# Expert bias of a capacity mixture: one bf16 product of three rows in place of one fp32 product of one row

**Profiler page.** The page is one execution under the profiler, slowest core; times in us unless marked ns, Lnnn a source line. Parts: engine busy times, 40 slices in busy tenths (PEclk is TensorE's granted clock), DMA queues, the critical chain, the costliest instruction groups (busy, mean ns, idle before and its releaser), DMA issues.

```text
span 953.5 us, 13463 instructions
## 1 busy us (share of the span) xinstructions
PE 782.0 (82%) x4216; PEld 587.8 (62%) x4216; DVE 630.0 (66%) x1698; ACT 335.5 (35%) x622; POOL 283.1 (30%) x284
## 2 busy tenths in 40 slices
PE   7787998975888777579992899978999988779992
PEld 6555666653356656379972777645666665479971
DVE  3578889866997666365637746548657555666646
ACT  2322221225653662135540553313233221225530
POOL 1038113160001556614561101226000333304550
PEclk9899999997999999789995999989999999989995
DMA  9619950000001002247426000051000111214427
GB/s 281 121 61 374 345 185 0 1 1 1 0 1 34 1 0 82 97 117 251 135 79 220 1 1 1 1 162 49 1 1 1 44 46 45 89 51 142 133 85 257
DMA packets 55474, 83.30 MB, mean 87 GB/s; under 512 B 14688, under 2 KB 44384, under 8 KB 55136
## 3 DMA queue, kind: packets, MB, share of 16 engines
q1 hardware_dynamic: 48496, 63.52, 21.3%
q0 software_dynamic: 6912, 18.95, 5.6%
HBM read 61.41 MB, written 37.95 MB: 104 GB/s over the span
## 4 chain that ended last, share of the span: by engine, by line
PE 51%; DVE 24%; ACT 8%; issue 7%; DVEq 6%; DMA 2%; POOL 1%; another core or an unknown queue 0%; SPq 0%; ACTq 0%; POOLq 0%
PE sh L700 14%; PE ob L700 11%; PE sh L1076 6%; PE ob L1076 6%; PE pt L668 4%; DVE sm L1796 2%; DVE work L1800 2%; DVE work L1788 2%; DVE mx L1786 2%; ACT work L1337 2%; DVEq L1785 2%; PE pt L700 2%; DVE x L2038 2%; PE pt L1068 2%; PE sh L1095 2%
## 5 line engine op out<-in xcount | busy, mean ns | idle before, releaser
L700 PE MATMUL sh<-area,xnT 128*128 128x512 f32 (+1 forms) x384 | 140.6, 517 | 7.7 <-issue 5.2
L533 POOL TENSOR_TENSOR rstd<-var,minush 128x4 f32<-128x4 f32 (+1 forms) x29 | 30.6, 1056 | 317.8 <-DVE var L1659 317.8
L700 PE MATMUL ob<-area,work 128*128 128x256 f32 x512 | 118.0, 384 | 7.6 <-ACT work L1274 7.6
L700 PEld LDWEIGHTS ob<-area,work 128*128 128x128 f32 x512 | 97.5, 192 | 34.1 <-issue 20.6
L597 POOL DMA_INDIRECT yt<-xn,work x80 | 76.9, 962 | 120.0 <-ACT xn L1518 88.6
L700 PEld LDWEIGHTS sh<-area,xnT 128*128 128x128 f32 x384 | 65.6, 204 | 61.2 <-issue 58.0
L1337 ACT ACTIVATE work<-work 128x1024 f32<-128x1024 f32 x32 | 33.8, 1058 | 174.9 <-DVE work L1788 94.9
L588 POOL DMA_INDIRECT xg<-area,dest x64 | 63.1, 986 | 70.3 <-DVE dest L2030 52.7
L668 PE MATMUL pt<-ident,work 128*128 128x128 f32 (+1 forms) x292 | 40.8, 278 | 27.1 <-DVE work L1800 11.8
L668 PEld LDWEIGHTS pt<-ident,work 128*128 128x128 f32 (+1 forms) x292 | 32.8, 139 | 35.1 <-issue 16.0
L700 PE MATMUL ob<-area 128*128 128x256 f32 (+1 forms) x152 | 40.5, 421 | 16.7 <-issue 7.1
(11 more groups left out here) (298 smaller groups left out, 1656.6 us busy)
## 6 DMA issues: line engine op xcount, KB each, us to landing
work<-xg SPq DMA_DIRECT2D x80, 129.0 KB
area<-in_L_ffn_w SPq DMA_DIRECT2D x4, 2048.0 KB, 12.7
area<-yt SPq DMA_DIRECT2D x8, 1024.0 KB, 9.1
area<-in_L_xattn_Wq SPq DMA_DIRECT2D x2, 1024.0 KB, 9.8
x<-in_x SPq DMA_DIRECT2D x1, 2048.0 KB, 15.4
area<-in_L_xattn_Wo SPq DMA_DIRECT2D x2, 1024.0 KB, 16.1
area<-in_L_xattn_Wkv SPq DMA_DIRECT2D x2, 1024.0 KB
out<-x SPq DMA_DIRECT2D x4, 512.0 KB, 2.9
```

The source lines that it names most:

```text
L533: pool.tensor_tensor(rstd[:, n], var[:, n], minush[:, n], ALU.pow).then_inc(given, 1)
L700: mm = pe.matmul(o, a, b, start=(k == 0), stop=(k == len(lhs) - 1))
```

**Starting point.**

- median of three runs: 952.01 us
- profiled execution, its own time: 955.21 us
- its span, first to last instruction: 953.5 us
- PE busy: 782.0 us, 82%
- DVE busy: 630.0 us, 66%
- chain that ended last: PE 51%, DVE 24%, ACT 8%, issue 7%, DVEq 6%
- mean granted clock of TensorE: 0.932

**Task.**

```python
logits = hs @ w_gate
probs = softmax(logits, axis=1)
best = argmax(probs, axis=1)
mask = one_hot(best, E)
gate = sum(probs * mask, axis=1)
locations = cumsum(mask, axis=0) - 1
mask = mask * (locations < C)
...
expert_out = dispatched @ w_expert + b_expert
combined = combine.reshape(-1, E * C) @ expert_out
```

**Change tried.** It makes three bf16 rows that add up to the fp32 bias, and adds them by one bf16 product over 96 rows. `bias_parts`, new on VectorE, runs once, in stage 3, between `shared_sums` and the loop over pairs. It clears a bf16 tile of 256 columns that lies on `bo0`, and writes into row 0 the bias rounded to bf16, into row 32 what the rounding of row 0 left, and into row 64 what was left after both; the other rows stay 0. A semaphore says when it is done, and PE waits for it before stage 5. The third product of each tile is then `onesb[0:96, :]` by `be2_parts[0:96, :]`.

```diff
+        be2_parts = bo0[:, 0:D // 2].bitcast(BF16)
...
+        bias_split = sem("bias_split")
...
             pe.wait_ge(pt_moved, start_of("pt", 5) + PRE["pt"][5])
+            pe.wait_ge(bias_split, 1)
             for b in straight:
                 router(5, b, 1, NE, 2)
                 for pair in range(2):
@@
                         mm = product(ob[slot][:, q * D:(q + 1) * D],
-                                     [T(5, b)[:, k, j * P:(j + 1) * P] for k in range(KD)] + [ones[0:1, :]],
-                                     [wexp[:, k * D:(k + 1) * D] for k in range(KD)] + [be2[0:1, :]])
+                                     [T(5, b)[:, k, j * P:(j + 1) * P] for k in range(KD)] + [onesb[0:96, :]],
+                                     [wexp[:, k * D:(k + 1) * D] for k in range(KD)] + [be2_parts[0:96, :]])
@@
+            def bias_parts():
+
+                dve.memset(be2_parts[:, :], 0.0)
+                for r, before in ((0, 0), (32, 1), (64, 2)):
+                    row, part = be2[r:r + 1, :], be2_parts[r:r + 1, :]
+                    for _ in range(before):
+                        dve.drain()
+                        dve.tensor_copy(part, row)
+                        dve.drain()
+                        dve.tensor_tensor(row, row, part, ALU.subtract)
+                    dve.drain()
+                    ins = dve.tensor_copy(part, row)
+                ins.then_inc(bias_split, 1)
@@
                 if stage == 7:
                     for q, (dst, src) in enumerate(split7):
                         dve.wait_ge(w_hi, q + 1)
                         dve.tensor_tensor(dst[1], src, dst[0].bitcast(F32), ALU.subtract).then_inc(w_lo, 1)
+                else:
+                    bias_parts()
 
                 for i in range(NPAIR + 2):
```

**Forecast.** PE was taken to bound stage 5, through which the chain of waits runs. A gain of 8.8 us there less 2.4 for the split is 6.4, so 945.6 us against a median of 952.0; range 942.5 to 950.5.

**After the run.** The kernel now needs 1.2% less time.

| | before | after |
|---|---|---|
| median of nine runs each | 954.45 us | 942.88 us |
| lowest and highest | 944.97, 959.11 | 937.32, 945.50 |
| profiled execution, its own time | 955.21 us | 944.81 us |
| its span | 953.5 us | 943.1 us |
| PE busy | 782.0 us, 82% | 776.1 us, 82% |

The ratio of the times is 0.9881, with a 95% interval of 0.9843 to 0.9918: the change is 11.4 us faster at the middle (1 less 0.9881, times 954.45), between 7.8 and 15.0. The spans of the two profiled executions differ by 10.4. The time lies in the forecast's range, 2.7 us under the forecast itself (945.6) and 0.4 over the range's low end. The ratio is less kind to it: the change is 1.2% faster, where within 1% had a chance of 0.90. The time is inside the range even so because the median of the kernel before is 2.4 us higher over nine runs than over the three that the forecast counted from.

What follows compares the result with a forecast made beforehand.

Steps and rivals of the forecast that it cites:

- The gain of stage 5: Cheaper bias products on PE shorten stage 5 by 8.8 us: 8.4 from seven pairs of tiles, 0.44 from the eighth.
- the upper bound of the pair: On PE in stage 5, with no edge left, a pair of tiles takes 2.05 in place of 3.35 us, 1.30 saved.
- The deduction of 0.1: On PE, 0.1 us less gain per pair, since a 0.19 fp32 load has only 0.11 of bf16 streaming to hide under.
- The last pair: At stage 5's end, the eighth pair gives only 0.44 us, since VectorE's first adds wait for the counts.
- The wait before stage 6: The wait put down to "issue" ahead of stage 6's first scores grows by 0.8, from 4.46 to 5.2 us.
- Rival B: On PE, the 96-row product keeps its edges whatever its tile; stage 5 gives 6.0, time 948.4 us; chance 0.14.
- The size of an edge pair: On PE, loading one-row weights and going back to 128 rows costs each fp32 bias product 0.18 us beyond streaming.
- The split's cost of 2.4 us: On VectorE in stage 3, 4.2 us of split outlasts 1.56 of idle time, so the loop over pairs starts 2.4 late.
- rival C: VectorE starves of instructions during the split, which takes 8.4 us and costs 6.6; time 949.8 us; chance 0.12.
- rival D: The split is hidden because the loop's first pairs close up; time 943.2, or 941.6 with the upper bound; chance 0.09.
- Rival E: Stage 5's end doesn't move, something fixed ends the wait before stage 6; the split's cost remains, 954.4 us; chance 0.03.
- the forecast's own 943 to 948: Range in us for the forecast case alone, from the bounds of gain and split cost; chance of that case 0.60.

Runs made afterwards that it cites:

- The second profile of the kernel before: The kernel before, run once more without any edit to get another profile; its span was 953.4 us.
- the bf16 kernel: The changed kernel with the bias product over row 0 alone, in bf16, the two rest parts left out; median 946.27 us, ratio 0.9932 to the kernel before.
- the lengthened split: The changed kernel with 30 more casts of the bias, each with a drain, in the split on VectorE; median 949.03 us, ratio 0.9942 to the kernel before.

**Why the prediction was right, and which step was not.**

**The gain of stage 5** was forecast as 8.8 us and is 9.76 (60.28 less 50.52). Taken apart by the chain: seven pairs at 1.22 less are 8.5, forecast 8.4. The two groups of L839 in block 0, 2.98 and 2.97 before, are 2.79 and 2.77 now, 0.4 in all: they too stood behind a one-row product. With 0.8 for the last pair, below, that is the whole. By starts, which take that edge in, the upper bound of the pair was 1.30 and it is 1.31 (3.35 less 2.04). The deduction of 0.1, for a fp32 load that would not fit under 0.11 of bf16 streaming, was wrong: that load has no idle time ahead of it.

**The last pair** was given 0.44. From the counts to stage 6 it was 8.08 us (626.38 to 634.46) and is 7.26 (617.24 to 624.50), 0.82 less. 0.44 of it is the path through VectorE that was forecast; the rest is about the gap of 0.41 put down to "issue" before L2382, which was taken as fixed and is gone, since all four additions now stand in one piece. From the timeline of VectorE in the changed kernel:

```profile
619.30 1.66 DVE L2401 SCALAR_TENSOR_TENSOR x<-ob,sr,x 128x256 f32<-128x256 f32 x4
```

The second profile of the kernel before has the gap as well, also 0.41, so it wasn't chance. The bias product doesn't make it: with the split alone and the old product the first adds begin 2.06 us after the counts (626.32 and 624.26), as in the changed kernel, and not 2.39. The stage takes 60.27 there all the same, since the second pair's adds wait for PE. What makes the gap was not tried. The wait before stage 6 grew by 0.4 where 0.8 was forecast, since VectorE ended that much earlier without the gap.

**Rival B** (the 96-row product keeps the edges) is refuted: no idle time before the loads, and 96 rows take the time of 128 to 0.03 us. The Trainium skill, "TensorEngine Tiling (Array Packing)", "Key Properties", says that a change of tiling mode drains TensorE; the runs agree that a change costs time, 0.31 us a product for the one-row kind in fp32. In this kernel 96 rows pay nothing beside 128. The Trainium skill, "TensorE: Matmul & The Clock Gate", "The mechanism", says in its list that a load overlaps a running product only where row groups differ, though a sentence above that list also allows a background weight buffer. The runs speak against the list's sentence: 128-row loads of 0.18 to 0.19 hide behind 128-row products at a pace of 0.22, and the load that differs is the one that waits 0.33.

**The size of an edge pair** was put at 0.18, from the bias's own 0.62 less 0.44 of streaming. It is 0.31 a product by the stage and 0.34 by the starts. The 0.44 was right (574.06 to 574.49 is 0.43). But an edge also slows the records next to it: the four records of the second tile take 0.87 with 128 rows (574.49 to 575.36), and 1.06 between two one-row products (573.94 to 575.00 in the bf16 kernel). The last record ahead of an edge is late too: tile one takes 1.04 up to its bias, and 0.95 or 0.94 where there is no edge. The pair's total of 2.05 was right because it was built from the pace of records and not from the edge.

**The split's cost of 2.4 us is the step that failed.** Its length was right, 3.9 us of a forecast 4.2, and rival C, starvation in it, did not occur. What failed is the sentence that VectorE is done at 410.61 and idles 1.56. That was so in the one profiled execution of the kernel before, in which the table took 14.4 us with idle time put down to "issue". What those gaps were, stalls of instruction supply or something else, no run shows. 7.1 for the same work in stage 7 stood beside it, and I used the pair of rows only to ask what such stalls might do to the split, not what they had done to the cover, nor that the late table had released the fetch. In the second profile the cover is 8.92, and a split of 3.9 disappears in it. The outcome is that of **rival D** (943.2 forecast by it, 942.88 measured), by another mechanism: nothing closes up, the loop simply isn't late. What sets the loop's start is the later of the scatters and the table, then the fetch and the transposes; the lengthened split shows the limit, at 4.8 us more. How much the split costs in an execution whose table is that slow was not tried, since none of the later profiled ones was.

**Rival E** is refuted: stage 6 moved with stage 5.

**The sum.** With 9.8 in place of 8.8 and 0 in place of 2.4 the forecast would have been 952.0 less 9.8, which is 942.2, against 942.88. The medians differ by 11.6, the ratio gives 11.4. That the time fell into the range is in part luck. A gain 1.0 too low and a cost 2.4 too high moved the forecast the same way, and the range held because it had been stretched down for rival D; the forecast's own 943 to 948 was missed by 0.1. That own range doesn't follow from the bounds either. With every bound on its bad side the time is 949.1 (6.0 less 3.1), and on its good side 943.1 (10.4 less 1.5), which is not below 942.5, as the sentence on chances has it. The 1.6 us of the ratio's 11.4 beyond 9.8 are inside the interval of the ratio (7.8 to 15.0) and not explained by any run. The profiled spans leave less: 953.4 for the second profile of the kernel before and 943.1 after are 10.3, of which 9.76 are stage 5.

**What to carry to other kernels.**

A small product can cost as much by its shape as by its streaming: between 128-row neighbours a one-row product paid 0.34 us at its edges beside 0.43 of streaming in fp32, and 0.24 beside 0.11 in bf16, and filling the rows with zeros cost PE nothing. Before an added piece of work is priced against an idle time, look at what set that idle time's end and its start. A start that lies behind long idle times put down to "issue" can be a matter of one execution, and the same code elsewhere in the trace (here the table of stage 7) tells how long it takes without them. Follow the chain back, too, to see whether the slow piece is itself in it. Measured from what released the loop in the other thirteen profiles, the last scatter of GpSimd, its start stayed from run to run (8.84 to 9.29 us where the split wasn't lengthened).

**What the hardware showed that was not expected.**

- The tile alone gives half of what the change gives: the same fp32 product, with 127 rows of zeros, saves 4.95 us of 60.28 over 16 products. In bf16 the same step saves less, 3.1 (53.7 less 50.5).
- 96 rows cost what 128 cost (50.52 and 50.49 us), 64 rows what one costs in the pair (2.45). The tile counts, and it has to fit the neighbour: behind a 64-row bias the 64-row products of L854 are 0.19 shorter.
- The same instructions on VectorE took 14.4 us in one profiled execution and 7.5 to 7.7 in thirteen others, while the span of the same kernel was the same (953.5 and 953.4): the loop started 2.9 us later, its 20th pair 1.6 later, and stage 5 0.6 later.
- In both kernels whose bias product is bf16 and below 96 rows the granted clock fell once in block 2 of stage 5, at a cost of 1.6 us; in the profiles of those with 96 or 128 rows, and in the three with the fp32 row, each pair of the stage took the same time. Whether the rows make the clock fall is open.
